# A compare moved from GpSimd to VectorE, masks moved from VectorE to GpSimd, and a shorter chain for the softmax factors

**Profiler page.** One profiled execution on the slowest core, in us unless ns is written; L12 is line 12 of the kernel. 1 busy time (PEld: TensorE's weight loads), 2 busy tenths in 40 slices (PEclk: granted clock), 3 DMA queues, 4 the chain that ended last, 5 costly groups with the idle time before them and its releaser, 6 DMA issues.

```text
span 3644.7 us, 49039 instructions; the slowest of 8 cores (3596.1 to 3644.7 us)
## 1 busy us (share of the span) xinstructions
PE 3232.9 (89%) x15618; PEld 1517.7 (42%) x15618; DVE 2081.2 (57%) x3453; ACT 1539.1 (42%) x2764; POOL 677.4 (19%) x603
## 2 busy tenths in 40 slices
PE   5999999979998988999889899898952999997999
PEld 2444444434444444444444444444420444443444
DVE  3643444457788877888787787777864222322000
ACT  2432223336666666666666666666760000000000
POOL 0111111122222222223222222222100111001110
PEclk9999999989999999999999999999975999998999
DMA  9999999856777677666867676777557878768653
GB/s 228 275 220 273 271 258 276 246 144 132 157 149 150 132 147 155 141 145 140 166 128 150 144 148 136 150 147 148 107 95 208 247 251 251 246 223 258 230 183 143
DMA packets 835722, 673.90 MB, mean 185 GB/s; under 512 B 684048, under 2 KB 741520, under 8 KB 815888
## 3 DMA queue, kind: packets, MB, share of 16 engines
q1 hardware_dynamic: 809760, 587.38, 62.7%
q0 software_dynamic: 25712, 83.38, 11.2%
HBM read 447.82 MB, written 71.30 MB: 142 GB/s over the span
## 4 chain that ended last, share of the span: by engine, by line
PE 48%; DMA 20%; DVE 14%; issue 10%; ACT 5%; SPq 3%; DVEq 0%; POOL 0%; ACTq 0%; POOLq 0%
PE psum L1042 11%; PE psum L1124 8%; PE psum L1179 8%; DMA wst<-wpr 8%; PE psum L1093 7%; PE psum L1114 6%; DMA fca<-wfc 4%; PE psum L1184 3%; DVE negm L795 3%; PE psum L1141 3%; ACT psum L1005 2%; DMA pt_big<-p_big 2%; PE psum L1063 2%; DMA ksw<-ke 1%; SPq L468 1%
## 5 line engine op out<-in xcount | busy, mean ns | idle before, releaser
L1093 PE MATMUL psum<-krot,qrot 128*128 128x512 bf16 x2048 | 628.3, 389 | 78.4 <-ACT p_sml L1005 52.5
L1124 PE MATMUL psum<-xown,qfc 128*128 128x512 bf16 x2560 | 658.6, 385 | 37.9 <-DVE o_sb L909 24.3
L1179 PE MATMUL psum<-qpr,h_c 128*128 128x512 bf16 x2560 | 581.4, 386 | 102.8 <-DMA h_c<-hT_scr 57.9
L795 DVE TENSOR_REDUCE negm<-psum 128x1 f32<-128x1024 f32 x384 | 468.8, 1221 | 264.0 <-PE psum L1093 258.5
L1005 ACT ACTIVATE p_big<-psum,negm 128x1024 bf16<-128x1024 f32 x320 | 356.4, 1114 | 328.3 <-DVE negm L795 277.5
L1179 PEld LDWEIGHTS psum<-qpr,h_c 128*128 128x128 bf16 x2560 | 250.7, 99 | 424.0 <-issue 133.0
L1005 ACT ACTIVATE psum<-psum,mfin 128x1024 f32<-128x1024 f32 x384 | 416.4, 1084 | 6.4 <-PE psum L1093 5.0
L1124 PEld LDWEIGHTS psum<-xown,qfc 128*128 128x128 bf16 x2560 | 251.2, 99 | 359.4 <-issue 73.8
L631 POOL TENSOR_TENSOR h_t<-relu 128x512 bf16<-128x512 f32 x160 | 174.9, 1093 | 940.8 <-ACT relu L1022 940.8
L1093 PEld LDWEIGHTS psum<-krot,qrot 128*128 128x128 bf16 x2048 | 191.0, 99 | 290.8 <-issue 136.5
L885 DVE TENSOR_SCALAR qpr<-wst,thr 128x1024 bf16<-128x1024 f32 x80 | 60.6, 757 | 384.6 <-DMA wst<-wpr 384.4
(11 more groups left out here) (103 smaller groups left out, 3657.5 us busy)
## 6 DMA issues: line engine op xcount, KB each, us to landing
h_c<-hT_scr SPq DMA_DIRECT2D x32, 2560.0 KB, 13.5
fca<-wfc SPq DMA_DIRECT2D x80, 512.0 KB, 6.7
pra<-wpr SPq DMA_DIRECT2D x80, 512.0 KB, 7.1
fcst<-wfc SPq DMA_DIRECT2D x40, 1024.0 KB, 5.9
wst<-wpr SPq DMA_DIRECT2D x80, 512.0 KB, 7.7
x_t<-xp SPq DMA_DIRECT2D x32, 1024.0 KB, 6.4
o_c<-o_scr SPq DMA_DIRECT2D x32, 1024.0 KB, 15.0
ksw<-ke POOLq DMA_DIRECT2D x192, 128.0 KB, 4.3
```

Source lines behind the costliest of these rows:

```text
L795: v.tensor_reduce(negm[:, j, vv, t:t+1], src, axis=ax, op=ALU.max, negate=True).then_inc(sem["smax"], 1)
L1093: ins = t_.matmul(psum[:, c0+b2*512:c0+(b2+1)*512], qrot[h % 2][:, i*128:(i+1)*128], krot[h % 2][:, :, b*256:(b+1)*256], start=True, stop= ...
L1124: ins = t_.matmul(psum[:, bank:bank+512], qfc[fb % 2][:, cb*128:(cb+1)*128], xown[:, cb, tc*512:(tc+1)*512], start=(cb == 0), stop=(cb == ...
L1179: t_.matmul(psum[:, bank:bank+512], h_c[z % 2][:, fb, c0:c0+128], qpr[q % 2][:, fs, :], start=(fb == 0), stop=False)
```

**Starting point.**

| what | value |
|---|---|
| time, median of 3 runs (lowest to highest) | 3637.2 us (3631.76 to 3807.81) |
| the profiled execution's own time | 3646.21 us |
| its span, slowest core | 3644.7 us (cores 3596.1 to 3644.7) |
| busy over the span: TensorE, VectorE, ScalarE, GpSimd | 3232.9, 2081.2, 1539.1, 677.4 us |
| from 1400 to 1800 us: the same four | 359.11, 321.21, 266.44, 107.37 us of 400 |
| from 1400 to 1800 us: granted TensorE clock, DMA share | 0.98, 0.71 |
| plain rescaling of a small unit: 1024, 512, 256 columns | 477, 345, 279 ns each |
| first operation of the factor chain, 1400 to 1600 us | min 155, median 167, max 3568 ns |
| transposition, issue to landing, 1400 to 1800 us | 3.1, 6.0, 11.8 us (min, median, max) |

**Computes.**

```python
xn = layernorm(x)                                   # over the last axis
q, k, v = xn @ Wq + bq, xn @ Wk + bk, xn @ Wv + bv   # 16 heads of 128
q, k = rope(q), rope(k)
attn = softmax(q @ k.T / sqrt(128)) * tril           # mask after the softmax
x = x + (attn @ v) @ Wo + bo + square(relu(xn @ tern(w_fc).T)) @ tern(w_proj).T

def tern(w):
    m = max(mean(abs(w)), 1e-5)
    return m * where(w > 0.7*m, 1, where(w < -0.7*m, -1, 0))
```

**Change tried.** The first FFN compare goes from GpSimd's list to VectorE's, in the same slot. VectorE rescales the whole last chunk of a unit with one plain multiply; GpSimd multiplies the diagonal blocks with the mask one slot later, and the transposition waits for that and is issued one slot later than before (slots 4 and 7). In the factor chain, two small multiplies that also accumulate their row sum take the place of one multiply and a reduction.

```diff
-                if 1 <= wdw <= NPAIR and s in (3, 6):
+                if 1 <= wdw <= NPAIR and s in (4, 7):
                     u = wdw - 1
-                    v = 0 if s == 3 else 1
+                    v = 0 if s == 4 else 1
...
-                    sy.wait_ge(sem["scaled"], 2*u + v + 1)
+                    sy.wait_ge(sem["masked"], 2*u + v + 1)
...
+        def mask_unit(g, u, vv):
+
+            j = ORDER[u % 8]
+            diag = p_unit(j, vv)[:, j*512:(j+1)*512].rearrange("p (s k) -> p s k", s=2)
+            c0 = vv*128
+            g.wait_ge(sem["scaled"], 2*u + vv + 1)
+            g.tensor_tensor(diag[:, :, c0:c0+128], diag[:, :, c0:c0+128], mk2[:],
+                            ALU.mult).then_inc(sem["masked"], 1)
...
+                if 1 <= slot // 8 <= NPAIR and slot % 8 in (3, 6):
+                    mask_unit(g, slot // 8 - 1, 0 if slot % 8 == 3 else 1)
...
-                for fb in tern_first.get(slot, ()):
-                    g.wait_ge(sem["fc"], 16*(fb + 1))
-                    if fb >= 2:
-                        g.wait_ge(sem["fg"], 4*(fb - 1))
-                    g.tensor_scalar(qfc[fb % 2][:], fcst[:], thr[:, 1:2], None,
-                                    ALU.is_lt).then_inc(sem["lt"], 1)
...
-            v.scalar_tensor_tensor(lf[:].rearrange("p v t -> p (v t)"),
-                                   lsum[:, j, :, :].rearrange("p v t -> p (v t)"), HUGE,
-                                   fac[:, j, :, :].rearrange("p v t -> p (v t)"),
-                                   ALU.min, ALU.mult).then_inc(sem["d_lf"], 1)
-            v.wait_ge(sem["d_lf"], u + 1)
-            v.tensor_reduce(lrow[:], lf[:], axis=AX.X, op=ALU.add).then_inc(sem["d_ls"], 1)
+            for vv in range(2):
+                ins = v.scalar_tensor_tensor(lf[:, vv, :], lsum[:, j, vv, :], HUGE, fac[:, j, vv, :],
+                                             ALU.min, ALU.mult, accum_out=lrow[:, vv, :])
+            ins.then_inc(sem["d_ls"], 1)
...
-            g = gain[:, j, vv, last:last+1]
-            d0 = last*1024
-            if j % 2 == 1:
-                v.tensor_scalar(pu[:, d0:d0+512], pu[:, d0:d0+512], g, None, ALU.mult)
-                d0 += 512
-            diag = pu[:, d0:d0+512].rearrange("p (s k) -> p s k", s=2)
-            if vv == 1:
-                v.tensor_scalar(diag[:, :, 0:128], diag[:, :, 0:128], g, None, ALU.mult)
-            c0 = vv*128
-            v.scalar_tensor_tensor(diag[:, :, c0:c0+128], diag[:, :, c0:c0+128], g, mk2[:],
-                                   ALU.mult, ALU.mult).then_inc(sem["scaled"], 1)
+            d0, d1 = last*1024, (j + 1)*512
+            v.tensor_scalar(pu[:, d0:d1], pu[:, d0:d1], gain[:, j, vv, last:last+1], None,
+                            ALU.mult).then_inc(sem["scaled"], 1)
...
+                for fb in tern_first.get(slot, ()):
+                    v.wait_ge(sem["fc"], 16*(fb + 1))
...
+                    if fb >= 2:
+                        v.wait_ge(sem["fg"], 4*(fb - 1))
+                    v.tensor_scalar(qfc[fb % 2][:], fcst[:], thr[:, 1:2], None,
+                                    ALU.is_lt).then_inc(sem["lt"], 1)
```

**Forecast.** Second stage bound by TensorE, 90% busy, so gains come only from its idle 180 us of 1,800. VectorE 75 us lighter, 40 credited to TensorE, 20 debited for later transpositions: net 20 off 3637.2; predicted 3615 us, between 3565 and 3665.

**After the run.** Faster: a run takes 1.2% less time than it did.

| | before | after |
|---|---|---|
| ratio to before, with its 95% interval | 1 | 0.988 (0.9858 to 0.9901) |
| time of the profiled execution | 3646.21 us | 3594.16 us |
| its span, slowest core (all cores) | 3644.7 us (3596.1 to 3644.7) | 3592.6 us (3540.2 to 3592.6) |
| second stage, mean of the eight cores | 1942.2 us | 1899.8 us |
| before it / behind it, mean of the eight cores | 763.6 / 914.1 us | 763.4 / 906.4 us |

The kernel became 1.2% faster. The median of all four executions of the changed kernel (3661.11 us) says nothing here, because in two of them one die or both ran at a lower granted TensorE clock (0.86 to 0.93 against 0.96 to 0.97); the other two took 3591.9 and 3594.16 us.

What follows compares the result with a forecast made beforehand.

Steps and rivals of the forecast that it cites:

- The sum as written: Second stage: of VectorE's 75 us, about 40 credited to TensorE, 20 debited for later transpositions, net 20 us less against 3637.2.
- The relief from GpSimd's compare: VectorE, second stage: without GpSimd's compare beside it, the factor chain's first operation returns about 30 us.
- the one operation: First operation of VectorE's rescaling-factor chain: averages 0.41 us against a median of 0.17, once 3.6 us beside GpSimd's compare.
- The price: VectorE takes over 40 compares of 2048 columns, at most 1.5 us each, about 60 us in all.
- The masks: VectorE loses masked multiplies and separate rescalings, pays for wider plain ones: net 105 us less; GpSimd takes 256 masks, 140 us.
- the common rate: Second stage: of the 75 us by which VectorE gets lighter, about 40 are credited to TensorE.
- The latency: Mask and transposition come one slot, about 1.8 us, later; 20 us debited for the later transpositions.
- ScalarE's wait for its buffer: ScalarE waits 46 us for the transposition to free its buffer; this was allowed to double.
- The feared loss of 1 us in most windows: Strongest way to end slower: transposition misses its buffer, ScalarE loses about 1 us in most of 128 windows, about 3720 us.
- The chain: Rescaling factors on VectorE: a reduction of 0.16 us traded for a second small multiply, near zero.
- TensorE's wait for evacuations: TensorE's waits for late evacuations, 24 us behind VectorE, should mostly go.

**Why the prediction was right in its time and wrong in its parts.**

The main cause of the gain is that GpSimd no longer runs the compare of 2048 columns, which blocked VectorE's operations with two SBUF inputs for up to 4 us each. With the compare moved to VectorE alone the kernel took 0.983 of the time of before (0.976 to 0.990). The second stage, from the first to the last score matmul (1942.2 us before, mean of the eight cores), fell by 62.6 us, more than the 42.4 of the whole change. With the compare running on both engines the blocking was back and the kernel took 1.014 (1.004 to 1.023). That GpSimd's own list gained by losing the compare is not seen: VectorE's wait for the DMAs that GpSimd issues stayed at 23 to 25 us.

The time: forecast 3615 us, in a range of 3565 to 3665, within 2%. The ratio of 0.988 to 3637.2 is 3594 us, inside the range; the gain was about twice the 22 us forecast. The sum as written, 20 us off 3637.2, gives 3617. That the total came out so near was luck, as its parts show. The parts of the sum fared like this:

- **The relief from GpSimd's compare was mis-sized.** The forecast gave 30 us back to VectorE, from the one operation whose mean stood far above its median, against 60 us for the compares: the compare's move was booked as a net load on VectorE. The price was about right (1.33 us each, 53 us). So was the one operation (32 us shorter with the compare moved alone). But all of VectorE's other instructions together became 88 us shorter in that kernel, as the same blocking sat in the rotary addition (1897 ns against 692 for the same size), the rotary products and some rescalings. The outlier that was seen was a sign of a mechanism, and the other rows were not searched for it.
- **The masks were booked as the large gain, and were a loss.** Forecast: 105 us off VectorE, the bulk of the credit. They did come off (2081.2 to 1975.9 us busy with the masks moved alone), but that kernel took 1.007 of before. The lighter rescaling by itself, seen in a kernel that leaves the mask multiplication out, gives 18.6 us of the stage. The step that failed is the common rate at which VectorE's time was turned into TensorE's, 40 us out of 75. Durations added up, the blocks were worth 119 us of the stage for 90 us of VectorE's time (the kernel with the compare on both engines, VectorE's three slots later, against the one with it on VectorE alone), and the lighter rescaling 18.6 us for 102 (77 in busy time).
- **The latency was named, but with a wrong mechanism and a low price.** Forecast: one slot of 1.8 us later, 20 us. The transposition starts 0.95 us behind the end of the rescaling in place of 0.14, so 0.81 us later and not a slot: the wait for the mask (0.67 us on GpSimd, and two hand-overs between engines) sets the start. The hand-over costs 44.4 us of the stage, the difference to the kernel that leaves the mask multiplication out. One cost was not in the forecast at all: GpSimd's rotary swap DMAs come later behind the masks, and VectorE waited for them 67 us, where it was 31 without the mask multiplication. ScalarE's wait for its buffer was expected to double, and in the mean of the cores went from 34.9 to 64.5 us. The feared loss of 1 us in most windows didn't come. The masks took GpSimd 171 us (0.667 us each), where 140 were forecast.
- **The chain** was forecast near zero, and alone measured 0.997 (0.993 to 1.001).
- **TensorE's wait for evacuations** was expected mostly to go; over `o_sb` and `ke` it went from 46.6 to 13.6 us in the mean of the cores.

The stage in one line, mean of eight cores: 1942.2 before, - 62.6 for the compare, - 5.6 for the chain, - 18.6 for the lighter rescaling, + 44.4 for masks on GpSimd and the later transposition = 1899.8. The chain's 5.6 us lie within the scatter between two executions of one kernel. So the forecast of the total profited from two errors of opposite sign. The kernel with the compare and the chain changed and the masks left on VectorE, 0.976 of before (0.967 to 0.986), is the better one.

TensorE's clock takes part in these figures. It was granted at the lower of its two levels (1.2 of 2.4 GHz) for 105 us of the stage before, 66 with the compare moved alone, 155 with it on both engines, 100 with the whole change and 74 without the mask multiplication, each a mean of the cores. TensorE's idle time in these five (223, 178, 259, 189 and 154 us) stands nearly in the same order. In the kernel before, on one core, TensorE waited 3.5 us for a late row maximum, and the granted clock then fell from 1.00 to 0.50 for 3 us. TensorE's waits of over 2 us in the stage were 31 per core before, 14 with the compare moved alone and 46 with it on both engines. Of the 62.6 us, 46 were idle time and 17 were matmul time.

**What to carry to other kernels.**

Where one form of an operation has a mean far above its median, or two forms of equal size differ, look at what the neighbour engine does at those moments before pricing anything: here one long GpSimd instruction held up short VectorE instructions that it shares no data with. Price a move between engines by what it does to the chain from rescaling to transposition to the buffer, not by busy time: some 100 us off a busy engine brought 18.6 us of the stage, and one more hand-over of 0.8 us, repeated 256 times, cost 44.4.

**What the runs showed of the hardware.**

- A GpSimd compare of 2048 f32 columns (5.43 us) held VectorE's operations with two SBUF inputs until 1.86 to 1.88 us before its own recorded end (260 cases), and a plain bf16 rescaling to its end (5.46 us for 256 columns). It did not touch operations that read PSUM (1.22 us for a row maximum). Where a VectorE operation with two SBUF inputs had come first, the compare shows 6.38 us. VectorE does the same compare in 1.28 to 1.40 us.
- GpSimd's masks of 256 bf16 columns took 0.667 us each, and the rotary addition stayed at 692 ns in the changed kernel, with all 256 masks there. All stretches of VectorE beside GpSimd came to 13 us per core in that kernel, against 123 before: short GpSimd operations did little harm.
- An accumulator output of VectorE shows up as a second instruction of 81 ns behind the first.
